# Five filler matmuls in two waits of TensorE, with new step tables, in a fused attention and convolution block

## The edit

Two matmuls on the tile of zeros are issued right before the wait for the block means, and three right before the wait for the index of the chosen blocks. They write the bank of the window products, which nothing reads at that time. Nearly all step tables are set anew, which changes some orders: on ScalarE the copy FQ (FQC_AT) now stands behind the block job and the second parts of bands 2 and 3 stand later; on SyncE the first placement of band 2 stands behind the first shift and the masks of band 2; on GpSimd the third part of band 3 stands ahead of the start of the output. Among the late jobs of TensorE the last projection (Y_AT) moves ahead of a product and the last hidden matmul (PIN_AT) behind one.

```diff
@@ -95,52 +95,52 @@
 
 
 
-LEAD = 85
-FEED_AT = (-72, -66, -42, -30)
-RES_AT = (-85, -64, -61, -37)
-SECOND_AT = (-57, -48, -24, -14)
-BK_AT = (-35, -18, -9, -7)
-POOL_AT = (-25, -24, -24)
-SUMS_AT = (-31,)
+LEAD = 93
+FEED_AT = (-65, -58, -34, -27)
+RES_AT = (-93, -63, -63, -46)
+SECOND_AT = (-50, -44, -16, -6)
+BK_AT = (-40, -27, -20, -17)
+POOL_AT = (-22, -22, -22)
+SUMS_AT = (-30,)
 BLOCK_AT = (-20,)
-FQC_AT = (-32,)
+FQC_AT = (-18,)
 FILL_AT = ()
-PLACE_AT = (-50, -26, -18, -3)
+PLACE_AT = (-50, -23, -16, -1)
 A_AT = (-21, -21, -18, -14, -8, -8, -8, 3, 7, 9, 9, 11, 16, 18, 18, 20)
-S_AT = (-10, 5, 12, 22)
-O_AT = (9, 17, 25, 33)
-D_AT = (10, 21, 27, 70)
-N_AT = (12, 23, 28, 83)
-Y_AT = (16, 26, 30, 86)
+S_AT = (-13, 5, 12, 22)
+O_AT = (9, 16, 24, 31)
+D_AT = (10, 21, 27, 66)
+N_AT = (12, 23, 27, 86)
+Y_AT = (15, 25, 30, 88)
 
 C_AT = (4, 7, 10, 12)
-W_AT = (11, 12, 15, 20, 20, 23, 23)
-V_AT = (16, 24, 24, 28)
+W_AT = (10, 10, 15, 19, 20, 22, 23)
+V_AT = (17, 24, 26, 29)
 E_LAG = 1
 R_LAG = 2
 
-RANK_AT = (-20,)
-INDEX_AT = (-13,)
-CHOSEN_AT = (-7,)
-KEYS_AT = (-4,)
+RANK_AT = (-19,)
+INDEX_AT = (-14,)
+CHOSEN_AT = (-6,)
+KEYS_AT = (-3,)
 FOLDQ_AT = (1,)
-FOLDB_AT = (-1,)
+FOLDB_AT = (0,)
 FOLDV_AT = (6,)
-FOLDT_AT = (9,)
-VALUES_AT = (-9, -8, 10, -3)
+FOLDT_AT = (13,)
+VALUES_AT = (-9, -6, 10, -1)
 B_AT = (-5,)
-G_AT = (-11, -6, -2)
-R_AT = (7, 13)
+G_AT = (-14, -6, -1)
+R_AT = (7, 14)
 GATES_AT = 2
 
-PIN_AT = (29, 38, 89)
-H_AT = (116, 117)
-M_AT = (29, 32, 34, 73, 83, 85, 86, 90, 98, 101, 101, 101)
-TAP_AT = (34, 44, 46, 46, 46, 61, 71, 73, 76, 78, 89, 89, 92, 93, 94, 102, 104, 105, 112, 117, 123, 124, 125, 127)
-GELU_AT = (79, 94, 94, 96, 117, 120)
-Z_AT = (110, 128, 134)
-L_AT = (128, 147, 153)
-END = 156
+PIN_AT = (28, 49, 100)
+H_AT = (128, 129)
+M_AT = (31, 33, 34, 75, 87, 88, 89, 90, 103, 104, 104, 104)
+TAP_AT = (38, 47, 49, 52, 52, 67, 73, 76, 76, 78, 86, 89, 92, 93, 98, 102, 102, 102, 110, 115, 124, 124, 124, 124)
+GELU_AT = (87, 101, 101, 104, 117, 125)
+Z_AT = (121, 126, 137)
+L_AT = (136, 158, 163)
+END = 166
 
 WNAMES = ("wq2", "wk2", "wv2", "wq0", "wq1", "wk0", "wk1", "wv0", "wv1", "pj0", "pj1")
 WCOL = {n: C * k for k, n in enumerate(WNAMES)}
@@ -483,9 +483,9 @@
             place(1, 2)
             taps()
             late_weights()
-            place(2, 0)
             shift(0)
             mask_rows(2)
+            place(2, 0)
             place(2, 2)
             shift(1)
             place(3, 0)
@@ -643,8 +643,8 @@
             weights(3)
             gates_ready()
             third_part(2)
+            third_part(3)
             start_output()
-            third_part(3)
             gate_diagonals(0)
             weights(4)
             normalized(0)
@@ -743,6 +743,8 @@
                         pe.wait_ge(sem("feat_right"), 2)
                         conv_bank_read = True
 
+                    for _ in range({"block": 2, "index": 3}.get(kind, 0)):
+                        mm(bank(PRODUCT_BANK), warm[:, 0:C], warm[:], start=True, stop=True)
                     if kind == "block":
                         pe.wait_ge(sem("blk_ready"), 1)
                         pe.wait_ge(sem("w_loaded"), 16)
```

## The program it belongs to

```python
x = x + depthwise3x3(x, pos_w) + pos_b
blk = mean over 8x8 blocks of x                          # 49 per image
scores = lin(gelu(lin(blk, s1_w, s1_b)), s2_w, s2_b)
idx = top_k(scores, 4); K_sel = blk[idx]
y_cmp = mha(Q, blk, blk); y_sel = mha(Q, K_sel, K_sel)   # 8 heads
y_win = attention of each pixel over its 7x7 window
g = softmax(lin(ln(Q), g_w, g_b))
y = g0 * y_cmp + g1 * y_sel + g2 * y_win + Q
t = depthwise3x3(lin(y, pin_w), dw_w); x1, x2 = split(t)
out = ln(y + lin(gelu(x1) * x2, pout_w))
```

## Where the time went without the edit

| what | value |
|---|---|
| median of 3 runs | 132.08 us (132.02 to 132.43) |
| the profiled execution's own time | 131.35 us |
| its span on the slowest core | 129.4 us |
| busy: PE, DVE, ACT, POOL | 88%, 66%, 50%, 43% |
| the chain that ended last, share of PE, DVE | 54%, 22% |
| the warm matmul at step 0, in the chain | 0.32 us |
| longest wait of the products (L879) for the column sums (POOL D) | 0.8 us |

### Its profile

The page is one execution under the profiler, slowest core; times in us unless marked ns, Lnnn a source line. Parts: engine busy times, 40 slices in busy tenths (PEclk is TensorE's granted clock), DMA queues, the critical chain, the costliest instruction groups (busy, mean ns, idle before and its releaser), DMA issues.

```text
span 129.4 us, 2774 instructions; the slowest of 8 cores (128.0 to 129.4 us)
## 1 busy us (share of the span) xinstructions
PE 113.4 (88%) x996; PEld 82.2 (63%) x996; DVE 85.4 (66%) x212; ACT 64.2 (50%) x144; POOL 55.4 (43%) x106
## 2 busy tenths in 40 slices
PE   5799279996499999999989999999999899798660
PEld 2256045995387864537565777687789799695440
DVE  0399962248985668879896955432559949978443
ACT  3451414690652437446449825946462760723960
POOL 8700004400004950899794069002619107998300
PEclk9999955999558999999999999999999999999998
DMA  3999998688799820023600000000000000000012
GB/s 71 230 255 243 216 219 145 185 225 148 236 309 209 157 59 5 0 76 85 147 8 5 3 3 5 1 6 0 0 3 5 0 0 0 3 5 0 0 44 80
DMA packets 11547, 10.96 MB, mean 85 GB/s; under 512 B 5582, under 2 KB 10446, under 8 KB 11406
## 3 DMA queue, kind: packets, MB, share of 16 engines
q1 hardware_dynamic: 9086, 9.14, 30.6%
q10 hardware_dynamic: 2448, 1.65, 5.4%
HBM read 6.21 MB, written 0.40 MB: 51 GB/s over the span
## 4 chain that ended last, share of the span: by engine, by line
PE 54%; DVE 22%; issue 9%; POOL 6%; DMA 3%; ACT 3%; SPq 1%; DVEq 0%; POOLq 0%; ACTq 0%
DVE FP L1169 7%; DVE AC L1295 5%; PE banks L950 5%; PE banks L714 5%; PE banks L914 5%; PE banks L933 4%; PE banks L852 4%; DMA XQ<-in_xq 3%; PE banks L688 3%; PE banks L816 3%; PE banks L898 3%; PE banks L907 2%; PE banks L863 2%; PE banks L911 2%; PE banks L815 2%
## 5 line engine op out<-in xcount | busy, mean ns | idle before, releaser
L1045 ACT ACTIVATE P<-banks 126x480 f32<-126x480 f32 (+5 forms) x32 | 14.3, 452 | 18.0 <-PE banks L933 17.5
L879 PE MATMUL banks<-D,WT 128*128 128x140 f32 (+1 forms) x144 | 18.5, 282 | 1.3 <-POOL D L604 0.8
L879 PEld LDWEIGHTS banks<-D,WT 128*128 128x128 f32 x144 | 17.5, 190 | 2.6 <-issue 2.1
L1295 DVE SCALAR_TENSOR_TENSOR AC<-banks,vec,AC 128x280 f32<-128x280 f32 (+5 forms) x48 | 19.1, 474 | 0.0
L1325 DVE TENSOR_REDUCE wn<-banks 128x4 f32<-128x784 f32 (+2 forms) x16 | 13.6, 884 | 3.2 <-PE banks L898 3.1
L528 POOL TENSOR_TENSOR pk<-pr,pk 128x722 bf16<-128x722 f32 (+1 forms) x4 | 5.5, 1378 | 22.8 <-ACT pk L978 17.4
L538 POOL TENSOR_TENSOR YF<-YF,GW 128x232 f32<-128x232 f32 (+1 forms) x4 | 2.5, 629 | 25.6 <-DVE GW L1358 15.3
L950 PE MATMUL banks<-P,Vw 126*17 126x120 f32 (+5 forms) x256 | 10.7, 243 | 0.0
L933 PE MATMUL banks<-Q,K 128*128 128x120 bf16 (+5 forms) x128 | 10.2, 203 | 0.0
L1103 ACT ACTIVATE mb<-banks 128x280 f32<-128x280 f32 (+1 forms) x12 | 4.5, 387 | 10.4 <-POOL U L626 6.6
L1186 DVE SCALAR_TENSOR_TENSOR pr<-banks,vec,pk 128x232 f32<-128x232 f32 (+3 forms) x8 | 4.4, 566 | 7.7 <-ACT pk L974 7.6
(11 more groups left out here) (207 smaller groups left out, 247.5 us busy)
## 6 DMA issues: line engine op xcount, KB each, us to landing
K<-pk SPq DMA_DIRECT2D x12, 122.5 KB, 4.2
XF<-in_dwr SPq DMA_DIRECT2D x1, 1152.0 KB, 8.0
XF<-in_xf SPq DMA_DIRECT2D x2, 560.0 KB, 8.4
K<-in_cmask SPq DMA_DIRECT2D x3, 245.0 KB, 9.7
K<-pk ACTq DMA_DIRECT2D x6, 122.5 KB, 2.9
Q<-pk SPq DMA_DIRECT2D x12, 58.0 KB, 4.2
W<-in_wts SPq DMA_DIRECT2D x1, 544.0 KB, 10.7
W<-in_wts SPq DMA_DIRECT2D x1, 512.0 KB, 9.9
```

The lines of the kernel that those rows point to most:

```text
L879: last = mm(dst, WT[:, dy, part, C * grp:C * (grp + 1)], D[h][:, part, :, dy:dy + OUT], start=(dy == 0), stop=(dy == 2))
L1045: a(P[q % 4][0:keys, 0:n], bank(SCORE_BANKS[q % 2], keys, n), ACT.Exp, scale=SCALE).then_inc(sem("w_exp"), 1)
L1295: ve.scalar_tensor_tensor(out=o, in0=src, scalar=v(V_DW + 9 * grp + SIDE_TAPS[k]), in1=o, op0=ALU.mult, op1=ALU.add).then_inc(done, 1)
```

## Expected

The prediction took TensorE, busy nearly throughout after the early waits, to carry gains to the end: about 1.1 us from the fillers plus 0.2 us from the late tables, giving 130.8 us, range 129.7 to 132.0.

## Measured

Run time went up by 1.5%.

The changed kernel takes 133.87 us (median of 4 runs, 133.04 to 134.88) against 132.05 us before (4 runs); the ratio is 1.0151, with a 95% interval of 1.0095 to 1.0208. It is slower, by 1.0 to 2.1%, and the time lies above the predicted range. Ratios compare undisturbed executions alone, so a median over all executions can lie above what the ratio says.

The account below looks back on a forecast made before the run.

Parts of the forecast that it names:

- Two fillers fit into the wait for the block means and three into the wait for the index: TensorE's waits of 0.85 and 1.50 us on VectorE: fillers of 0.3 to 0.4 us each fit, costing nothing.
- the 1.7 us of the forecast: First logits and band 0's window values on TensorE: together give back about 1.7 us if fillers hold the clock up.
- The transpose of the maxima still waits for VectorE's split: TensorE reaches the transpose some 0.8 us early and waits for VectorE's split, ending at 37.38 us, which no filler shortens.
- the logits' gain: First logits on TensorE: 1.66 us becomes about 0.8 at full clock, but the gain is lost waiting for VectorE's split.
- The fillers' gain of about 1.1 us on the window values and the matmuls behind them: TensorE at full clock: 0.9 us from the values, some tenths from the score matmuls behind; should reach the end.
- A gain of 0.2 us by the late tables: Last band's projection one product earlier takes some of the products' 0.8 us wait for column sums; last hidden product later.
- The later hidden matmul: Late TensorE job, placed nearer the end; risk that it delays the last taps on VectorE by part of a product.
- The way to the other side: Fillers too few, clock falls anyway, later hidden matmul delays VectorE's last taps: 132.8 us; chance of slower 0.10.

## Afterwards

### Why the prediction was wrong

The forecast was 130.8 us, faster by 1.3 us; measured were 133.87 us, slower by 1.8 us. The change holds two effects of opposite sign, each larger than the forecast.

**The main cause, an order on ScalarE, was not in the sum.** The new tables put the copy of the queries, and with it the second part of band 2 and the four transfers that place it, later in ScalarE's order, so that the transfers' issues (2.5 to 3.2 us) stand ahead of the square of the first gate logits. VectorE waits 2.3 to 3.0 us for that square, and behind it in VectorE's order stands a copy that frees a bank of PSUM, the memory that matmuls write; TensorE waits 0.8 to 2.25 us for that bank. On five of eight cores the granted clock is at its half level in this stretch: on three it fell ahead of that wait, on two less than 1 us behind its end, and on the slowest core it is 0.50 from 41 to 50 us. From TensorE's first maxima of the window scores to its value matmuls of band 2 these five need 17.5 to 19.7 us, the three that keep the clock 15.8 to 15.9 us; before, the eight needed 15.3 to 16.1 us. Putting the placement behind the square, one number in one table, brings the changed kernel from 133.87 to 128.39 us. The prediction priced none of the jobs that move on ScalarE; it followed TensorE's jobs, and VectorE's as far as the split of the maxima.

The fillers have a part in the loss. With the late order kept and the fillers left out the kernel took 131.14 us, ratio 0.9813 (0.9764 to 0.9863) to the kernel before. On the five cores on which the fillers held the clock as far as the bank, TensorE waited 1.54 to 2.25 us for it; without them, in the one execution that was profiled, seven cores waited 0.24 to 0.73 us and one 2.12 us. That TensorE comes to the bank too early with them fits these waits, but it was not tested apart.

**Two fillers fit into the wait for the block means and three into the wait for the index: right.** They take 0.60 and 0.82 us and leave 0.31 us of a wait of 0.85 us and 1.12 us of one of 1.50 us; the flags come when they did. The logits and the values give back the 1.7 us of the forecast, 0.74 and 0.94 us, on the five cores on which the clock holds that far. That the fillers cost nothing is true of these two waits only.

**The transpose of the maxima still waits for VectorE's split: right.** On the slowest core TensorE came 0.86 us early, forecast 0.8 us, so the logits' gain was lost there.

**The fillers' gain of about 1.1 us on the window values and the matmuls behind them: the term of the sum that failed for the fillers.** It is right for a core on which the clock holds and no transfer is late: with the fillers alone in the kernel before, core 3 needs 14.34 us in place of 15.33 us from the first maxima to the values of band 2. But a program ends with its slowest core. In that run the clock fell all the same on four cores and two others waited 0.75 and 1.81 us for weights that were still on their way, and the kernel took 131.98 us against 132.25 us, ratio 0.9985 (0.9947 to 1.0024). The fillers are worth nothing that can be measured here. The prediction read one core and assumed that eight would do the same.

**A gain of 0.2 us by the late tables: mis-sized.** With the table entries of the late jobs alone, put into the kernel before, it took 128.63 us, 3.6 us less than before. Three waits of TensorE are gone there, 0.8, 0.6 and 0.5 us, all of which the profile before had shown, and the stretch that holds them is 2.1 us shorter; the rest of the 3.6 us is not explained. The sum took part of the first wait alone, by the earlier projection of the last band; which of the late entries took the three away was not tried. The later hidden matmul was set against them as a risk for the taps on VectorE; after the change TensorE waits for no tap.

**The way to the other side was half right.** It had the clock fall because the fillers were too few, and the later hidden matmul delay the end, 132.8 us. On three of the eight cores the clock did fall ahead of the new wait; but the loss goes with the new wait, as the kernel with the placement put right shows, and the late part became shorter.

The Trainium skill, page "TensorE: Matmul & The Clock Gate", section "HAM oscillation — how this bites in real kernels", tells of a matmul kernel in which TensorE's waits for transfers throttle its clock, so that the work behind each wait starts at the low rate. The trace agrees in part for core 1, which is at 0.50 from 41 us on behind its wait of 2.25 us, for a bank and not for a transfer; the first sixteen matmuls behind it, 0.89 us, still ran at about the full rate. The same page, in its section "Part 1: The HAM clock gate", says that the chip's watch on TensorE's activity runs freely and does not start with the kernel; the trace agrees so far as of eight cores with the same program three fell at the values of band 0, two behind the wait for the bank and three not at all, but it does not show that this is why.

### What to carry to other kernels

When a table of orders changes, walk every engine's order, not only that of the engine which gains: ask for each moved job what now stands behind it, transfer issues included, and which bank or flag the last of those frees. A filler that holds the clock up buys time only where nothing else becomes the next wait, on all cores; one core that falls sets the time. When a change mixes parts, time the parts alone: here the late placement with +5.5 us (in the changed kernel), the fillers with 0 and the late tables with -3.6 us (both in the kernel before) were hidden in +1.8 us. And try a part beside the others as well: the fillers, worth nothing alone, made another part's loss larger.

### What the runs showed of the hardware that was not expected

Issuing transfers is not free for the engine that issues them: the four of one placement took ScalarE 3.2 us in the changed kernel (35.65 to 38.83 us on core 1), 0.55 to 0.98 us each, while its profile gives a median of 2.5 us from issue to landing for those that move K. The Trainium skill, page "DMA: Bandwidth & Descriptors", section "Issuing engines are not separate DMA queues", calls the time to initiate a transfer usually small relative to the transfer itself; here an issue took a fifth to two fifths of that time, so it was not small, and the measurement decides.

A wait of much the same length ends at either level of the clock. In the changed kernel core 3 waited 1.54 us and core 7 1.64 us for the PSUM bank, and both stayed at 1.00; core 5 waited 1.67 us, and the values behind it took 1.93 us in place of 1.14 us. Cores 0, 3 and 7, which kept the clock here, are those on which it had been low earlier (0.81 from 15 to 24 us, the other five 1.00). With the fillers alone in the kernel before, cores 3 and 5 had been at 0.81 and kept it, but so did cores 0 and 7, which had been at 1.00. Why these go together was not tried.

In a trace the releaser is inferred: for the late square the trace names a matmul (L900) that the square does not need, and the cause was the engine's own issues, as the run that moved them shows.
